# Moving the mask of every second pair of heads from TensorE to VectorE

## The diff under test

Four of the eight pairs of each batch (1, 3, 5 and 7) no longer get the identity matmul with the mask; their q and k products start the accumulation. For each of these pairs VectorE adds the mask to the pair's two bias tiles in the ring, in place, with one instruction of 128x1024 elements, before the pair's reduction. GpSimd waits for these instructions too before it overwrites a mask.

```diff
+MASKED_BIAS_PAIRS = [1, 3, 5, 7]
...
@@ mask_values(b), GpSimd
                 if b >= 2:
                     pool.wait_ge(s_qk, H // 2 * (b - 1))
+                    pool.wait_ge(s_mb, len(MASKED_BIAS_PAIRS) * (b - 1))
...
@@ VectorE
+            def mask_bias(b, pair):
+
+                h = 2 * pair
+                slot = 2 * (b % 2) + h // CH
+                dve.wait_ge(s_maskv, b + 1)
+                for qt in range(QT):
+                    dve.wait_ge(s_bias[slot][qt], 16 * (b // 2) + 16)
+                v = ring[:, slot, :, h % CH:h % CH + 2]
+                nc.vector.tensor_tensor(v, v, maskb[:, b % 2].unsqueeze(2).to_broadcast([P, QT, 2, S]), ALU.add).then_inc(s_mb, 1)
+
             def reduce_head(b, h):
 
                 slot = 2 * (b % 2) + h // CH
+                if h % 2 == 0 and h // 2 in MASKED_BIAS_PAIRS:
+                    dve.wait_ge(s_mb, len(MASKED_BIAS_PAIRS) * b + MASKED_BIAS_PAIRS.index(h // 2) + 1)
...
@@ body(b), VectorE
                     xT_out(b + 1)
+                mask_bias(b, 3)
                 reduce_head(b, 4)
...
                     normalise_ctx(b - 1, 0)
+                mask_bias(b, 5)
                 reduce_head(b, 8)
...
                     constants2()
+                mask_bias(b, 7)
                 reduces(b, (12,))
...
                 reduces(b, (15,))
                 if prep:
+                    mask_bias(b + 1, 1)
                     reduces(b + 1, (0, 1))
...
@@ VectorE, before the first batch
             reduces(first, (0,))
+            mask_bias(first, 1)
             dve.wait_ge(s_load_v, 16 * len(loads_v))
...
@@ scores(b, pair), TensorE
-                for h in (2 * pair, 2 * pair + 1):
-                    mm(bank[h % HG][:], identb[:], maskb[:, b % 2].rearrange("p t s -> p (t s)"), start=True, stop=False)
+                masked = pair in MASKED_BIAS_PAIRS
+                if not masked:
+                    for h in (2 * pair, 2 * pair + 1):
+                        mm(bank[h % HG][:], identb[:], maskb[:, b % 2].rearrange("p t s -> p (t s)"), start=True, stop=False)
...
-                        ins = mm(score_ps[h % HG][:, qt], q_pad[rows, b % 2, slot % 2, c, qt * P:(qt + 1) * P], k_sb[rows, b % 2, c], start=False, stop=(qt == QT - 1))
+                        ins = mm(score_ps[h % HG][:, qt], q_pad[rows, b % 2, slot % 2, c, qt * P:(qt + 1) * P], k_sb[rows, b % 2, c], start=masked, stop=(masked or qt == QT - 1))
```

More of the change, by code:

```diff
@@ L213, in attention_block_kernel @@
         s_x = [sem("s_x0"), sem("s_x1")]; s_mk = [sem("s_mk0"), sem("s_mk1")]; s_bias = [[sem(f"s_bias{i}_{qt}") for qt in range(QT)] for i in range(RING)]
-        s_maskv = sem("s_maskv"); s_pool = sem("s_pool"); s_rstd = sem("s_rstd")
+        s_maskv = sem("s_maskv"); s_mb = sem("s_mb"); s_pool = sem("s_pool"); s_rstd = sem("s_rstd")
         s_stats6 = sem("s_stats6"); s_stats = sem("s_stats"); s_reduced = sem("s_reduced"); s_ptd = sem("s_ptd"); s_xT = sem("s_xT")
```

## What the kernel has to compute

```python
scores = jnp.einsum('bhqd,bhkd->bhqk', q / math.sqrt(HEAD_DIM), k)   # 16 heads of 16, S = 256
scores = scores + attention_bias                                     # a bias of its own for each head
scores = jnp.where(src_mask, -jnp.inf, scores.astype(jnp.float32))   # one mask for all 16 heads
probs = jax.nn.softmax(scores, axis=-1).astype(v.dtype)
ctx = jnp.einsum('bhqk,bhkd->bhqd', probs, v)
```

## Baseline

| | |
|---|---|
| median of 3 executions | 277.75 us (276.05 to 279.54) |
| the profiled execution's own time | 277.5 us |
| its span, slowest core | 275.6 us (the eight cores: 260.5 to 275.6 us) |
| TensorE busy (matmul) | 233.9 us, 85% |
| VectorE busy | 149.3 us, 54% |
| ScalarE busy | 136.6 us, 50% |
| GpSimd busy | 110.7 us, 40% |
| mean granted TensorE clock of the eight cores | 0.893 to 0.956 |
| chain that ended last, by engine | PE 61%, POOL 12%, DVE 9%, ACT 8%, issue 6% |

### One profiled run, no edit

One profiled execution on the slowest core, in us unless ns is written; L12 is line 12 of the kernel. 1 busy time (PEld: TensorE's weight loads), 2 busy tenths in 40 slices (PEclk: granted clock), 3 DMA queues, 4 the chain that ended last, 5 costly groups with the idle time before them and its releaser, 6 DMA issues.

```text
span 275.6 us, 4807 instructions; the slowest of 8 cores (260.5 to 275.6 us)
## 1 busy us (share of the span) xinstructions
PE 233.9 (85%) x1603; PEld 176.7 (64%) x1603; DVE 149.3 (54%) x516; ACT 136.6 (50%) x319; POOL 110.7 (40%) x308
## 2 busy tenths in 40 slices
PE   7599598999399989979899998788759689999762
PEld 7586457665267656647566665466749668999761
DVE  0526634647333455636545569744686744596743
ACT  1200325349434419646329674695874654384420
POOL 1311321647712347745237458777588400010000
PEclk9859856999857999999979999999997975999996
DMA  5999989045730009965000000000000000010101
GB/s 115 270 207 286 273 239 290 12 143 162 226 91 0 0 11 323 322 148 199 1 0 4 0 2 0 1 0 2 0 4 0 1 0 2 0 42 0 40 25 52
DMA packets 26008, 24.08 MB, mean 87 GB/s; under 512 B 4256, under 2 KB 25472, under 8 KB 25984
## 3 DMA queue, kind: packets, MB, share of 16 engines
q1 hardware_dynamic: 25136, 23.24, 29.4%
q10 hardware_dynamic: 848, 0.53, 0.7%
HBM read 22.72 MB, written 1.05 MB: 86 GB/s over the span
## 4 chain that ended last, share of the span: by engine, by line
PE 61%; POOL 12%; DVE 9%; ACT 8%; issue 6%; DMA 2%; ACTq 0%; POOLq 0%; DVEq 0%
PE bank L1218 11%; PE bank L1444 9%; PE bank L1431 8%; PE bank L1233 7%; PE bank L1280 7%; PE bank L1211 4%; PE bank L1289 3%; PE bank L1258 3%; DMA frq<-in_freqs 2%; POOL gd L355 2%; POOL gab L361 2%; ACT ring L959 2%; POOL gde L357 2%; DVE ring L586 1%; PE bank L1306 1%
## 5 line engine op out<-in xcount | busy, mean ns | idle before, releaser
L959 ACT ACTIVATE ring<-ring,nmax 128x256 f32<-128x256 f32 x128 | 56.0, 502 | 21.7 <-DVE nmax L586 21.7
L586 DVE CUSTOM_DVE_ANT_0 ring<-bank,ring 128x256 f32<-128x256 f32 x128 | 47.2, 408 | 20.4 <-PE bank L1218 20.2
L964 ACT ACTIVATE pT<-bank 128x512 f32<-128x512 f32 x52 | 30.4, 593 | 42.9 <-PE bank L1233 42.8
L1233 PE MATMUL bank<-ident,ring 128*128 128x128 f32 x256 | 42.9, 297 | 1.6 <-ACT pT L964 1.5
L355 POOL TENSOR_TENSOR gd<-grow,expo 64x1 f32<-64x1 f32 x32 | 19.1, 598 | 59.5 <-DVE grow L500 59.5
L1233 PEld LDWEIGHTS bank<-ident,ring 128*128 128x128 f32 x256 | 30.4, 150 | 18.2 <-issue 12.6
L1218 PE MATMUL bank<-k_sb,q_pad 32*128 32x256 f32 x256 | 40.0, 434 | 0.3 <-DVE k_sb L614 0.3
L1218 PEld LDWEIGHTS bank<-k_sb,q_pad 32*128 32x128 f32 x256 | 23.8, 201 | 17.7 <-issue 14.8
L1431 PE MATMUL bank<-hT_parts,w_high 128*128 128x256 f32 x128 | 25.7, 300 | 0.5 <-DVE hT_parts L696 0.5
L1211 PE MATMUL bank<-maskb,identb 128*128 128x512 bf16 x64 | 21.0, 412 | 5.3 <-DVE nmax L586 5.3
L1431 PEld LDWEIGHTS bank<-hT_parts,w_high 128*128 128x128 f32 x128 | 20.9, 201 | 2.1 <-issue 1.2
(11 more groups left out here) (162 smaller groups left out, 431.2 us busy)
## 6 DMA issues: line engine op xcount, KB each, us to landing
ring<-in_fside SPq DMA_DIRECT2D x16, 1024.0 KB, 9.8
w<-in_W SPq DMA_DIRECT2D x2, 1024.0 KB, 11.5
xt<-in_x SPq DMA_DIRECT2D x4, 256.0 KB, 7.8
out<-pT SPq DMA_DIRECT2D x4, 256.0 KB, 2.1
wada<-in_W_ada ACTq DMA_DIRECT2D x1, 512.0 KB, 7.1
wq<-in_Wq SPq DMA_DIRECT2D x1, 256.0 KB, 6.9
wk<-in_Wk SPq DMA_DIRECT2D x1, 256.0 KB, 8.0
mk<-in_mask SPq DMA_DIRECT2D x4, 64.0 KB, 7.4
```

Source lines behind the costliest of these rows:

```text
L586: nc.vector.tensor_tensor_reduce(out=v, in0=score_ps[h % HG][:, qt], in1=v, scale=-1.0, scalar=ROW_MAX_NEG, op0=ALU.add, op1=ALU.min, accu ...
L959: nc.scalar.activation(v, v, ACT.Exp, bias=nmax[:, b % 2, h, qt:qt + 1], scale=-1.0).then_inc(s_exp, 1)
L964: nc.scalar.activation(pT[:, h % (2 * HG)], tp_ps[h % 2], ACT.Copy).then_inc(s_pta, 1)
L1233: ins = nc.tensor.transpose(tp_ps[h % 2][:, kt, qt * P:(qt + 1) * P], ring[:, slot, qt, h % CH, kt * P:(kt + 1) * P], ident[:])
```

## Timing with the edit

The kernel now needs 4.0% more time.

The kernel after the change takes 289.77 us (median of 4 executions, 288.93 to 291.51), the kernel before 277.24 us beside it. The ratio is 1.040 with a 95% interval of 1.032 to 1.049: the change makes the kernel slower by 12.5 us.

The account below looks back on a forecast made before the run. The prediction took TensorE to bound the kernel from about 40 to 190 us. From 277.75 us it subtracted 6.9 us of mask matmuls and added 3.4 us of new waits, giving about 274.3 us, range 268.5 to 281.5.

Parts of the forecast that it names:

- TensorE sets the pace, and removing 32 mask matmuls is worth 6.9 us: From about 40 to 190 us TensorE is busy 134 of 150 us; 16 pairs each save 0.43 us of its time.
- Sixteen additions of about 1.2 us, 19.6 us in all: On VectorE: 419 ns for 256 elements and 687 ns for 512 give about 1.2 us for 1024, 19.6 us in all.
- Most fit into VectorE's idle time, because each stands some work ahead of the pair that needs it: From about 40 to 190 us VectorE goes from 80 to about 100 busy of 150 us, its idle time taking most additions.
- the trouble from 160 to 175 us: VectorE busy 11.9 of 15 us, TensorE only 12.8; three or four additions were expected to lie on the path there.
- The new waits cost 3 to 4 us, and the clock nothing: TensorE's new waits for VectorE were put at 3 to 4 of the 19.6 us; the sum had no clock term.
- The way to the other side: Half the additions hold TensorE up, 10 us; another low-clock stretch loses 6 us; about 287 us. Slower by over 2%: chance 0.13.

## Afterwards

### Why the prediction was wrong

The main cause: the additions on VectorE make TensorE's waits longer, and TensorE then runs longer at half clock. A core spends 77.9 us at half clock, 40.9 us before. The additions do it in two ways. The first is their place in VectorE's order: with the addition for pair 5 moved, in each batch, from right ahead of the reductions of heads 8 and 9 to a place where VectorE was idle, three waits of TensorE shrank from 1.9, 1.9 and 2.1 us to 1.1 us each, and the kernel took 283.4 us in place of 289.8 us, half of the 12.5 us that the change costs. The second goes through GpSimd, whose instructions stand still beside an addition: with each addition replaced by an instruction of the same length that reads one SBUF tile, the kernel took 285.7 us, 4.1 us less than the change.

Point by point, for a forecast of 274.3 us (268.5 to 281.5) against 289.8 us:

- *TensorE sets the pace, and removing 32 mask matmuls is worth 6.9 us.* Held, by thin evidence. With the matmuls removed and no additions made, the kernel took 271.8 us in the fastest of four executions, where the kernel before took 277.1 us in the fastest of seven; as a mean of the eight cores over all executions the gain was 4.0 us. About 0.5 us of it was lost in each of two waits for GpSimd.
- *Sixteen additions of about 1.2 us, 19.6 us in all.* Held: 1216 ns each, 19.4 us.
- *Most fit into VectorE's idle time, because each stands some work ahead of the pair that needs it.* This step failed. An addition delays not only the pair that it is for but whatever stands behind it in VectorE's order. The one for pair 5 stood ahead of the reductions of heads 8 and 9, for which TensorE's mask matmuls of pair 6 wait. The forecast looked for the trouble from 160 to 175 us, by the share of busy time. One of the three lengthened waits does stand in that part of the last batch (2.1 us, at 172 to 177 us in the change); the other two came one and two batches earlier, the first of them behind an addition ahead of which VectorE had just idled 1.8 us.
- *The new waits cost 3 to 4 us, and the clock nothing.* Mis-sized, as these terms of the sum: TensorE's idle time rose by 8.5 us as a mean of the cores, and the clock, which the sum put at nothing, cost 16.0 us. Busy time at half clock rose from 33.5 to 65.6 us, and half of the difference is what it costs. The sum is -6.9 + 8.5 + 16.0 = 17.6 us, and the mean span of the two profiled executions rose by 16.1 us.
- *The way to the other side: additions that hold TensorE up by 10 us, and one more low stretch for 6 us, 287 us.* This was the right mechanism, with a fair size for the holes and much too small a one for the clock (6 against 16.0 us). The chance given to it was small too: 0.13 for anything slower by over 2%.
- *GpSimd was left out of the sum.* Eleven of its instructions on core 0 take 0.8 to 1.0 us longer beside an addition (one of 0.18 us took 1.14 us), and TensorE's waits for the next x grew from 4.5 to 6.2 us and from 2.0 to 3.5 us, 0.5 us of each by the removal.

The missing matmuls by themselves did not lower the clock much: with the matmuls removed and no additions made, half-clock time was 44.1 us, and 59.0 us with the additions made and all the matmuls kept. Yet the two together make 77.9 us, so 15.7 us of the rise come only with both. TensorE reaches its waits earlier and stays in them longer (6.2 us in place of 5.7, 1.9 in place of 1.5); that this is what the clock answers to was not tested by itself. Nor did removing the matmuls beside the additions gain any time: with the mask matmuls kept the kernel took 287.7 us, 2.0 us less than the change.

What stays open is how the 12.5 us split. The 6.4 us of the move and the 4.1 us of GpSimd were each measured against the change, not together, on the slowest core and at other times than the change. Their order is not settled either: as a mean of the eight cores over all executions the move is worth 6.0 us and the replacement of the additions 8.8 us. And 3.8 us of mean span lie in the feed-forward part behind the last batch, which the change does not touch.

### What to carry to other kernels

Work that moves from a busy engine to one that is half idle must be priced by what stands behind it in that engine's order, instruction by instruction; the share of busy time tells nothing of that. Put it where the engine waits anyway, ahead of such a wait and not behind it. Ask too what it does to a third engine: here GpSimd stood still beside it. Where the bounding engine is TensorE, look at the waits it already has: three of 1.1 us, lengthened by 2.6 us together, cost some 6 us here, most of it by the clock. And of what is taken off TensorE's work ahead of a wait, a part comes back as a longer wait: 0.5 us in each of two waits with the mask matmuls removed alone, and with the additions beside it nothing of the removal was left.

### What the runs showed of the hardware that was not expected

- A TensorE that does useless work can be faster. With 24 and 8 transposes in two holes of 4.5 and 2.0 us the kernel before took 270.3 us in place of 280.2 us (medians), and 264.2 in place of 268.9 us as a mean of the eight cores over all executions.
- TensorE can be almost fully busy and stay at half clock for a while: from 70 to 85 us in the change it was busy for 13.15 of 15 us at 0.54, behind a wait of 6.2 us.
- What follows a wait is not settled by its length. In the change, the wait of 1.9 us near 90 us was followed within 2 us by a stretch at half clock on all eight cores, the wait of 1.9 us near 140 us on none, and the wait of 2.1 us near 174 us on all eight. In the kernel before, the wait of 1.1 us near 90 us was followed by one on three cores of eight.
- A GpSimd instruction of one element a partition took 1.14 us in place of 0.18 us beside a VectorE addition with two SBUF inputs, and 0.18 us again beside a VectorE maximum of the same 1.2 us that reads one. The Trainium skill states both sides of it (SBUF — State Buffer, Who interferes with whom): it names `tensor_reduce` as never contending on this chip.
